# Scoring the shortest query tile four heads at a time, moving two image transfers to another queue, and fetching the first expert pair early

## The chip, the cores and the metric

The kernel runs on one core of a Trainium2 chip. It is one program; the metric is the device time of one execution in microseconds (us), and lower is better. Three executions of the kernel before took 2829.8, 2843.3 and 2840.22 us, a median of 2840.22.

## What is computed

The input is 64 images of 3 x 224 x 224 and 64 texts of 128 tokens with 192 features, all in f32. The reference, cut to what matters here:

```python
# embed: image and four copies shifted by one pixel, 16x16 patches, LayerNorm, linear
xs = concat([x] + [shift(x, s) for s in shifts], axis=1)       # 15 channels
tn = layernorm(patches(xs)) * ln_gamma + ln_beta               # [64, 196, 3840]
h = concat([tn @ W + b, txt], axis=1)                          # [64, 324, 192]

# attention: 12 heads of 16, causal, with one sink logit a head
xn = norm_scale * layernorm(h) + norm_bias
q, k, v = split_heads(xn @ W_attn + b_attn); q, k = rope(q), rope(k)
att = where(causal, q @ k.T / 4, -inf)
att = softmax(concat([sink, att], axis=-1))[..., 1:]
h = h + ((att @ v) @ W_proj + b_proj) * rezero

# soft mixture of 64 one-slot experts
xn = rms_norm(layernorm(h)) ; logits = l2(slots) * scale @ l2(xn).T
y = softmax(logits, tokens) @ xn                               # [64, 64 slots, 192]
y = gelu(y @ fc1 + fc1_bias) @ fc2 + fc2_bias                  # 192 -> 768 -> 192 per slot
h = h + softmax(logits, slots).T @ y
```

## The kernel before

The kernel has two blocks. The first runs over the 64 images, the second over the 64 experts in 32 pairs.

**First block.** The function `run` (one for each engine) goes through steps b = -3 to 64, and each step works on several images at once: the dispatch part of the mixture for image b-1 (`moe`), the attention of image b (`att`), the projections and values of image b+1 (`mid`), the embedding of image b+2 (`front`), and SP loads image b+3. There is no scheduler: the program of every engine is written out by hand in one order, and the engines meet at semaphores (class `Signal`, whose `wait` counts the batches).

A step of PE has two halves of twelve heads. In the first half `scores` computes for each head the scores of queries against keys (line 533), in three query tiles `QTILES`: 68, 128 and 128 queries against 69, 197 and 325 keys (the sink is key 0). They serve for one thing, the row maximum. DVE masks each tile in place and reduces it with a custom operation (line 1073); the negated maximum goes to `negmax`. POOL splits the maxima into three bf16 parts (`mpart`), PE turns them (`maxima`, line 600), ACT copies them to `mt`, and ACT issues a DMA (`store_maxima`, line 797) that writes them into rows of `qst`: `mt[0]` for heads 0 to 5, `mt[1]` for heads 6 to 11. In the second half `scores_t` (lines 552 to 559) computes the scores with keys on the partitions, maxima already taken off by those rows; its first head waits for `max_in[0]`, its seventh for `max_in[1]`. ACT takes the exponentials to `prob`, and `values` (line 573) multiplies by the values. Between the heads PE does the rest: embed products (line 493), square sums (506), logits (666), and late in the step the dispatch product with `disp` (714), the projection (772).

The second half of DVE's step: maximum of the dispatch logits (1096), statistics of the embedding (1103), the new hidden state `h_new` (1130), its batch-norm statistics `bn` (956, over image tokens and text, so it waits for `txt_in`), head outputs `yraw` (1059), `xhat` (1143), `disp` (1149). PE's line 714 needs `disp`.

The DMA queues: SP issues, in this order in a step, the residuals (472, 473), image b+3's rows for copy 0 (`load_image`: three inner DMAs at line 302, outer rows at 304 and 306), `h_held` (444), the stacking of q and k of image b+1 (398 to 402, 13 DMAs for part 0), the text of image b+2 (454), the stacks of parts 1 and 2, the combine weights (465), and the side columns (390). ACT issues the rows for copy 1, the inner ones early in the step and the outer rows (two DMAs of 3 x 13 rows) after `split`, ahead of the logits and of `mt[0]`. Copy 0 and copy 1 are the same image shifted by eight columns.

**Second block.** `w1` and `w2` hold four pairs of experts. SP loads the biases `b1` twice (line 1400), then the first weights pair by pair (1377, 1379), and ACT loads the second ones. DVE splits the bias into a high and a low bf16 part (1549 to 1558); PE adds it by products with `pick` (line 1437) and multiplies pair 0 (line 1444), and so on. A weight load of a later pair waits for the pair four before it.

Of the kernel before, what the change touches and what calls it, by code (L numbers as in the profile page):

```python
# [22 lines left out]
BF16 = mybir.dt.bfloat16  # L23
# [44 lines left out]
QTILES = [(0, 68), (68, 128), (196, 128)]  # L68
TTILES = [(0, TILE), (TILE, TILE), (2 * TILE, TXT)]
# [21 lines left out]
def early_fusion_kernel(nc, x, txt, gamma, beta, W, bias, nscale, nbias, Wa, ba, Wproj, bp, sinks, rezero, slots, scale,  # L91
# [7 lines left out]
    with ExitStack() as ctx:  # L99
# [5 lines left out]
        y_all = sb("y_all", [128, 2, NS, B])  # L105

        with ExitStack() as layers:
# [12 lines left out]
            late = sb("late", [128, KEYS], F32, layers)  # L120
            cos_t = sb("cos_t", [128, 2, T], F32, layers)
# [3 lines left out]
            with ExitStack() as work:  # L125
# [5 lines left out]
                xw = tmp("xw", [2 * ROWS, GRID, IMG])  # L131
                xw_cols = xw[:].rearrange("p i (j w) -> p (i j) w", w=PATCH)
                xp = tmp("xp", [DEEP, WIN, PATCHES])
                sides = tmp("sides", [INNER, 2, PATCHES])
                strips, per_strip = tmp("strips", [128, PATCHES]), tmp("per_strip", [128, 1])
                xsq = tmp("xsq", [DEEP, WIN, PATCHES])
# [232 lines left out]
                def _(sp):  # L369
# [3 lines left out]
                    def load_image(b):  # L373
# [5 lines left out]
                        if b == 0:  # L379
                            load_copy(sp, b, 1)  # L380
# [23 lines left out]
                    def prepare():  # L404
# [11 lines left out]
                        sp.wait_ge(image_cleared, 1)  # L416

# [16 lines left out]
                    def step(b, i):  # L434
# [46 lines left out]
                def _(pe):  # L481
# [39 lines left out]
                    def scores(b, i, h):  # L521
# [8 lines left out]
                        for q, bk, col in ((2, bank, 0), (0, bank + 1, 0), (1, bank + 1, QTILES[0][1] + 1)):  # L530
# [249 lines left out]
                def _(act):  # L780
# [62 lines left out]
                    def step(b, i):  # L843
# [35 lines left out]
                        if b > -3 and has(b + 3):  # L879
                            load_copy(act, b + 3, 1, inner=False)  # L880
# [54 lines left out]
                        if has(b + 3):  # L935
# [7 lines left out]
                            fn(xsq[:], xp[:], ACT.Square).then_inc(sq_ready.sem, 1)  # L943
# [9 lines left out]
                def _(dve):  # L953
# [8 lines left out]
                    def prepare():  # L962
                        for n in range(3):
                            dve.memset(spread[n], 0.0).then_inc(cleared, 1)
                        dve.memset(xw[:], 0.0)
# [82 lines left out]
                        dve.memset(late[:, 0:KEYS - 128], 0.0)  # L1048
                        dve.tensor_copy(late[:, KEYS - 128:KEYS], causal_f)
# [10 lines left out]

                    def step(b, i):
                        moe, att, front = has(b - 1), has(b), has(b + 2)
                        for h in range(NH):
                            if att:
# [5 lines left out]
                                for q, bk, col in ((2, bank, 0), (0, bank + 1, 0), (1, bank + 1, QTILES[0][1] + 1)):  # L1070
# [49 lines left out]
                        if moe:  # L1120
# [3 lines left out]
                            dve.tensor_scalar(dexp[:], dexp[:], drec[:, 0:1], None, ALU.mult).then_inc(dn_ready.sem, 1)  # L1124
                        if front:
# [217 lines left out]
        with ExitStack() as work:  # L1343
# [7 lines left out]
            w1, w2 = tiles("w1_", [128, 3, F], PAIRS), tiles("w2_", [128, 2, FC * D], PAIRS)  # L1351
# [20 lines left out]
            def _(sp):  # L1372
# [26 lines left out]
                for j in range(2):  # L1399
                    sp.dma_start(hidden[0][NS * j:NS * (j + 1)], b1).then_inc(b1_in, 16)  # L1400
# [225 lines left out]
```

## Time and profile before

| | before |
|---|---|
| runs, us | 2829.8, 2843.3, 2840.22 (median 2840.22) |
| profiled execution, us | 2829.28 |
| its span, us (first to last instruction) | 2827.5 |
| its mean granted TensorE clock | 0.963 |
| PE busy | 2508.6 us, 89% |
| PE weight loads (PEld, beside the products) | 1902.3 us, 67% |
| DVE busy | 1813.8 us, 64% |
| ACT busy | 1400.8 us, 50% |
| POOL busy | 1019.9 us, 36% |
| DMA | 360.44 MB, mean 127 GB/s |

The times are all of the same kernel; the profiled execution is one of them, with its own time, and every duration below comes from it. Busy times are sums over stages that have different limits: a loop of 64 steps, then a stretch in which weights stream in. So the shares don't say what an edit is worth; the stretch and the wait that it touches do.

### The profile page before, as it was taken

How to read it: one execution, taken by the hardware profiler on the slowest of the kernel's cores; microseconds unless marked ns; L12 is line 12 of the kernel's file. 1: busy time of each engine (PE TensorE's matmuls, PEld its weight loads, DVE VectorE, ACT ScalarE, POOL GpSimd, SP SyncE).
4: the chain of work that ended last, by engine and by line, in shares of the span. 5: the costliest groups of instructions: out<-in, count | busy, mean ns of one | idle time of the engine just before them, and what ended most of it. 6: DMA issues, size and time to landing. Idle time of an engine off the chain costs nothing. (4 is left out here: it accounts for less than half of the span.)

```text
span 2827.5 us, 73753 instructions
## 1 busy us (share of the span) xinstructions
PE 2508.6 (89%) x25454; PEld 1902.3 (67%) x25454; DVE 1813.8 (64%) x8085; ACT 1400.8 (50%) x3057; POOL 1019.9 (36%) x1891
## 2 busy tenths in 40 slices
PE   5799999999989999999999999999999997699855
PEld 4577777777777777777777777777777775355522
DVE  5477777777777777777777777777777774111133
ACT  1456666665655566655566565656656553011000
POOL 4344444444444444444444444444444441000000
PEclk8899999999999999999999999999999986799978
DMA  4344444444444444444444444444444420899988
GB/s 110 90 104 103 105 104 104 102 105 105 101 100 103 104 102 106 104 103 103 105 103 105 104 105 104 102 104 105 103 103 104 105 68 26 269 314 311 276 242 283
DMA packets 387358, 360.44 MB, mean 127 GB/s; under 512 B 38888, under 2 KB 352329, under 8 KB 386986
## 3 DMA queue, kind: packets, MB, share of 16 engines
q1 hardware_dynamic: 298966, 256.73, 34.4%
q10 hardware_dynamic: 88020, 98.99, 13.4%
q8 instruction: 204, 3.34, 0.5%
q14 instruction: 168, 1.38, 0.2%
HBM read 194.45 MB, written 40.30 MB: 83 GB/s over the span
## 5 line engine op out<-in xcount | busy, mean ns | idle before, releaser
L1073 DVE CUSTOM_DVE_ANT_0 ps<-ps,late 128x325 f32<-128x325 f32 (+2 forms) x2304 | 748.2, 395 | 7.3 <-PE ps L533 2.6
L782 ACT ACTIVATE prob<-ps 128x590 f32<-128x590 f32 x768 | 484.4, 659 | 257.9 <-PE ps L559 240.4
L493 PE MATMUL ps<-window_w,xp 120*98 120x193 f32 x2048 | 436.7, 331 | 6.0 <-DMA xp<-sides 6.0
L533 PE MATMUL ps<-kst,qst 99*128 99x325 bf16 (+2 forms) x2304 | 330.6, 253 | 61.5 <-DVE negmax L1073 60.4
L533 PEld LDWEIGHTS ps<-kst,qst 99*128 99x128 bf16 (+1 forms) x2304 | 190.7, 105 | 215.6 <-DVE negmax L1073 145.3
L1073 DVE DVE_READ_ACCUMULATOR2_ANT negmax<- 128x1 f32 (+1 forms) x2304 | 317.0, 138 | 0.0
L493 PEld LDWEIGHTS ps<-window_w,xp 120*98 120x98 f32 x2048 | 299.1, 166 | 8.9 <-issue 6.9
L1280 POOL TENSOR_TENSOR rot<-by 128x324 f32<-128x324 f32 x64 | 56.0, 875 | 667.9 <-DVE by L1179 667.9
L736 PE MATMUL ps<-xt,wqk 97*128 97x324 f32 (+1 forms) x768 | 252.9, 453 | 1.7 <-ACT xt L782 1.7
L552 PE MATMUL ps<-qst,kst 128*128 128x127 bf16 x768 | 175.3, 228 | 85.6 <-DMA qst<-mt 55.5
L573 PE MATMUL ps<-prob,vaug 128*32 128x324 f32 (+2 forms) x4608 | 237.7, 339 | 0.4 <-ACT prob L782 0.4
L782 ACT ACTIVATE xp<-xw 108x784 f32<-108x784 f32 x128 | 203.4, 1594 | 1.2 <-DMA xw<-in_x_dram 1.2
L573 PEld LDWEIGHTS ps<-prob,vaug 128*32 128x32 f32 (+1 forms) x4608 | 133.5, 111 | 88.0 <-issue 13.1
L552 PEld LDWEIGHTS ps<-qst,kst 128*128 128x128 bf16 x768 | 78.2, 102 | 159.1 <-DMA qst<-mt 81.4
L554 PE MATMUL ps<-qst,kst 102*128 102x168 bf16 x768 | 182.3, 237 | 0.0
L1059 DVE COPY yraw<-ps 128x324 f32<-128x324 f32 x192 | 93.2, 485 | 125.4 <-PE ps L573 124.9
L557 PE MATMUL ps<-qst,kst 128*128 128x128 bf16 x768 | 171.8, 224 | 0.0
L736 PEld LDWEIGHTS ps<-xt,wqk 97*128 97x128 f32 (+1 forms) x768 | 133.9, 194 | 43.7 <-issue 3.9
L1228 POOL TENSOR_TENSOR by<-rot,part 128x648 f32<-128x648 f32 (+1 forms) x128 | 138.9, 1105 | 58.9 <-ACT part L782 58.9
L559 PE MATMUL ps<-qst,kst 128*128 128x69 bf16 x768 | 149.3, 194 | 0.0
L782 ACT ACTIVATE lexp<-z 98x192 f32<-98x192 f32 (+1 forms) x192 | 69.8, 363 | 159.7 <-DVE z L1084 151.0
L556 PE MATMUL ps<-qst,kst 102*128 102x69 bf16 x768 | 148.6, 193 | 0.0
(235 smaller groups left out, 5789.2 us busy)
## 6 DMA issues: line engine op xcount, KB each, us to landing
qst<-part SPq DMA_DIRECT2D x768, 60.8 KB
w<-in_L_ffn_fc_weight_dram ACTq DMA_DIRECT2D x32, 1152.0 KB, 10.7
xw<-in_x_dram SPq DMA_DIRECT2D x195, 189.0 KB
xw<-in_x_dram ACTq DMA_DIRECT2D x189, 189.0 KB
kst<-part SPq DMA_DIRECT2D x384, 81.0 KB
w<-in_L_ffn_fc_weight_dram SPq DMA_DIRECT2D x32, 768.0 KB, 9.4
h_held<-h_new SPq DMA_DIRECT2D x64, 288.0 KB, 6.4
kst<-part SPq DMA_DIRECT2D x768, 20.2 KB
```

The costliest lines, as they stand in the source:

```text
L493: mm = pe.matmul(ps[0:TILE, BK7, half * (D + 1):(half + 1) * (D + 1)], xp[:, q, TILE * half:TILE * (half + 1)], window_w[:, q, :], start=( ...
L533: mm = pe.matmul(ps[0:nq, bk, col:col + keys], qst[i][0:MAX_ROW, h, q0:q0 + nq], kst[i][0:MAX_ROW, h, 0:keys], start=True, stop=True)
L552: pe.matmul(ps[:, bank, 0:d1], k0, q[:, 0:d1], start=True, stop=False)
L554: pe.matmul(ps[:, bank, d1:EXPC], k0[0:STACK], q[0:STACK, d1:EXPC], start=True, stop=True)
L556: pe.matmul(ps[:, bank + 1, c1 + 128:c2], k1[0:STACK], q[0:STACK, d2:T], start=True, stop=True)
L557: pe.matmul(ps[:, bank + 1, c1:c1 + 128], k1, q[:, d1:d2], start=True, stop=False)
L559: pe.matmul(ps[:, bank + 1, c2:EXPC], k2, q[:, d2:T], start=True, stop=True).then_inc(st_mm.sem, 1)
L573: mm = pe.matmul(ps[STRIP * s:STRIP * (s + 1), BK6, q0:T], vaug[i][0:nk, k, h, :], prob[0:nk, h % 8, col:col + T - q0], start=(k == 0), st ...
L736: mm = pe.matmul(ps[:, SC + g, 0:T], wqk[0:k, c, g, :], xt[0:k, c, 1:KEYS], start=(c == 0), stop=(c == 1))
L782: return nc.scalar.activation(out_, in_, f, **kw)
L1073: last = dve.tensor_tensor_reduce(out=ps[0:nq, bk, col:col + keys], in0=ps[0:nq, bk, col:col + keys], in1=late[0:nq, gone:gone + keys], sc ...
L1228: pool.tensor_tensor(rest[:, wave], rot[:, wave], part[0][:, wave], ALU.subtract).then_inc(rest_ready.sem, 1)
```

## The change

There are three edits.

*Four heads at once.* For heads 0, 4 and 8, PE first writes a causal mask into four blocks of 69 columns of a bank, by a product of `ident_b` with `short_mask`, and then adds the products of the 68-query tile for that head and the next three. DVE takes the four maxima with one `tensor_reduce` (negated) into `negmax[0:68, 0, h:h+4]`. In the other nine heads the 68-query tile is left out of `scores` and of the custom operations, which go on for the other two tiles.

*Outer rows.* The two DMAs of outer rows of copy 1 go from ACT's program to SP's, behind those of copy 0.

*First expert pair.* The image and pixel buffers (`xw`, `xp`, `xsq`) become parts of two buffers that live in both blocks. In step 62, when the last image is through them, SP loads the biases and the weights of pair 0 there; in step 63 DVE splits the bias (`split_expert_bias`), after `dexp` is scaled and before the first head output. The second block begins with pair 0 in place and loads pairs 1 to 3.

```diff
+SHORT = QTILES[0][1]
+QUAD = 4
...
+        image_store, pixel_store = sb("image_store", [128, GRID * IMG]), sb("pixel_store", [128, 2 * WIN * PATCHES])
+        first_up = image_store[:, 0:UP].rearrange("p (c f) -> p c f", c=3)
+        first_down = pixel_store[:, 0:2 * FC * D].rearrange("p (j f) -> p j f", j=2)
+        b1_whole, b1_rest = image_store[:, BIAS], pixel_store[:, BIAS]
+        b1_high, b1_low, pick = sb("b1_high", [128, F], BF16), sb("b1_low", [NS, F], BF16), sb("pick", [128, NS], BF16)
+        first_up_in, first_down_in, b1_in = (ctx.enter_context(nc.semaphore(n)) for n in ("first_up_in", "first_down_in", "b1_in"))
...
+            short_mask = sb("short_mask", [SHORT, SHORT + 1], BF16, layers)
...
                        load_copy(sp, b, 0)
-                        if b == 0:
-                            load_copy(sp, b, 1)
+                        load_copy(sp, b, 1, inner=(b == 0))
...
+                    def load_first_experts():
+
+                        xp_ready.wait(sp, B - 1)
+                        sides_ready.wait(sp, B - 1)
+                        embed_mm.wait(sp, B - 1)
+                        strips_mm.wait(sp, B - 1)
+                        for j in range(2):
+                            sp.dma_start(b1_whole[NS * j:NS * (j + 1)], b1).then_inc(b1_in, 16)
+                        sp.dma_start(first_up[:, 0:2], fc1[0:2, 0:128].rearrange("j p f -> p j f")).then_inc(first_up_in, 16)
+                        for j in range(2):
+                            sp.dma_start(first_up[NS * j:NS * (j + 1), 2], fc1[j, 128:D]).then_inc(first_up_in, 16)
+                        sp.dma_start(first_down, fc2[0:2].rearrange("j (p c) d -> p j (c d)", c=FC)).then_inc(first_down_in, 16)
...
+                        if b == B - 2:
+                            load_first_experts()
...
+                        if h % QUAD == 0:
+                            keys = SHORT + 1
+                            pe.matmul(ps[0:SHORT, bank + 1, 0:QUAD * keys].rearrange("p (h k) -> p h k", k=keys),
+                                      ident_b[0:SHORT, 0:SHORT], short_mask[:].unsqueeze(1).broadcast_to((SHORT, QUAD, keys)),
+                                      start=True, stop=False, skip_group_check=True)
+                            for n in range(QUAD):
+                                pe.matmul(ps[0:SHORT, bank + 1, n * keys:(n + 1) * keys], qst[i][0:MAX_ROW, h + n, 0:SHORT],
+                                          kst[i][0:MAX_ROW, h + n, 0:keys], start=False, stop=True, skip_group_check=True)
+                        for q, bk, col in ((2, bank, 0), (1, bank + 1, QUAD * (SHORT + 1))):
                             q0, nq = QTILES[q]
                             keys = q0 + nq + 1
...
-                        if b > -3 and has(b + 3):
-                            load_copy(act, b + 3, 1, inner=False)
...
+                        dve.memset(short_mask[:, 0:1], 0.0)
+                        dve.tensor_copy(short_mask[:, 1:SHORT + 1], causal_f[0:SHORT, 0:SHORT])
...
+                    def split_expert_bias():
+
+                        for j in range(2):
+                            dve.tensor_copy(pick[NS * j:NS * (j + 1)], ident[NS * j:NS * (j + 1), NS * j:NS * (j + 1)])
+                        dve.wait_ge(b1_in, 32)
+                        dve.tensor_copy(b1_high[:], b1_whole)
+                        dve.drain()
+                        dve.tensor_tensor(b1_rest, b1_whole, b1_high[:], ALU.subtract)
+                        dve.drain()
+                        dve.tensor_copy(b1_high[NS:128], b1_rest[NS:128])
+                        dve.tensor_copy(b1_low[:], b1_rest[0:NS])
...
+                                if h % QUAD == 0:
+                                    keys = SHORT + 1
+                                    dve.tensor_reduce(negmax[0:SHORT, 0, h:h + QUAD], ps[0:SHORT, bank + 1, 0:QUAD * keys].rearrange(
+                                        "p (h k) -> p h k", k=keys), AX.X, ALU.max, negate=True)
+                                for q, bk, col in ((2, bank, 0), (1, bank + 1, QUAD * (SHORT + 1))):
                                     q0, nq = QTILES[q]
                                     keys, gone = q0 + nq + 1, KEYS - 129 - q0
...
+                        if b == B - 1:
+                            split_expert_bias()
...
-            w1, w2 = tiles("w1_", [128, 3, F], PAIRS), tiles("w2_", [128, 2, FC * D], PAIRS)
-            b1_high = work.enter_context(nc.sbuf_tensor("b1_high", [128, F], BF16))
-            b1_low = work.enter_context(nc.sbuf_tensor("b1_low", [NS, F], BF16))
-            pick = work.enter_context(nc.sbuf_tensor("pick", [128, NS], BF16))
+            w1 = [first_up] + [t[:] for t in tiles("w1_", [128, 3, F], PAIRS - 1)]
+            w2 = [first_down] + [t[:] for t in tiles("w2_", [128, 2, FC * D], PAIRS - 1)]
...
-                for j in range(2):
-                    sp.dma_start(hidden[0][NS * j:NS * (j + 1)], b1).then_inc(b1_in, 16)
-                for n in range(PAIRS):
+                for n in range(1, PAIRS):
                     load_up(n)
-                    if n == 0:
+                    if n == 1:
                         sp.dma_start(b2_all[:], b2).then_inc(b2_in, 16)
...
-                    if n == 0:
-                        pe.wait_ge(b1_split, 1)
...
-                for n in range(PAIRS):
+                    act.dma_start(w2[p], fc2[2 * n:2 * n + 2].rearrange("j (p c) d -> p j (c d)", c=FC)).then_inc(w2_in[p], 16)
+
+                for n in range(1, PAIRS):
                     load_down(n)
...
```

The order of issues on SP, from the residuals to the first stack, before (names are target and source, x3 a repeat):

```order
L472 DMA residual_image<-h 98x384
L473 DMA residual_text<-h 128x192
L302 DMA xw<-in_x_dram 16x14x216 x3
L304 DMA xw<-in_x_dram 3x13x216
L306 DMA xw<-in_x_dram 3x13x216
L444 DMA h_held<-h_new 128x576
L398 DMA qst<-part 8x12x324
```

and now:

```order
L496 DMA residual_image<-h 98x384
L497 DMA residual_text<-h 128x192
L312 DMA image_store<-in_x_dram 16x14x216 x3
L314 DMA image_store<-in_x_dram 3x13x216
L316 DMA image_store<-in_x_dram 3x13x216
L314 DMA image_store<-in_x_dram 3x13x216
L316 DMA image_store<-in_x_dram 3x13x216
L466 DMA h_held<-h_new 128x576
L407 DMA qst<-part 8x12x324
```

Two more issues stand ahead of `h_held`, the stack of part 0 and the text, which follows that stack. On ACT, from the strips to the first `mt` DMA, before:

```order
L782 ACTIVATE strips<-ps 128x196
L782 ACTIVATE part<-by 128x648
L782 ACTIVATE part<-by 128x324
L304 DMA xw<-in_x_dram 3x13x216
L306 DMA xw<-in_x_dram 3x13x216
L782 ACTIVATE logit<-ps,beta_t 98x64 x2
L782 ACTIVATE logit<-ps,beta_t 128x64
L782 ACTIVATE mt<-ps 18x324
L797 DMA qst<-mt 3x6x324
```

and now:

```order
L814 ACTIVATE strips<-ps 128x196
L814 ACTIVATE part<-by 128x648
L814 ACTIVATE part<-by 128x324
L814 ACTIVATE logit<-ps,beta_t 98x64 x2
L814 ACTIVATE logit<-ps,beta_t 128x64
L814 ACTIVATE mt<-ps 18x324
L829 DMA qst<-mt 3x6x324
```

The two image DMAs no longer stand ahead of the `mt` DMA in ACT's program.

## Rows read from the trace of the kernel before

**Rows 1.** Busy time by stage: stretch, length, then PE, PEld, DVE, ACT, POOL busy, clock, DMA, GB/s.

```profile
100.00:2300.00 2200.00, 2045.26 (x22324) 1618.13 (x22325) 1618.77 (x7515) 1312.51 (x2880) 948.00 (x1785) 0.99 0.42 103
2409.00:2436.00 27.00, 7.40 (x32) 2.56 (x32) 5.64 (x9) 2.09 (x2) 2.87 (x4) 0.62 0.97 318
2436.00:2672.00 236.00, 221.68 (x1716) 125.70 (x1718) 39.10 (x59) 24.30 (x30) 0.00 (x0) 0.99 1.00 302
```

**Rows 2.** Timeline, PE, one step (start us, us busy, engine line operation out<-in count [idle before<-releaser]).

```profile
2067.07 0.42 PE L533 MATMUL ps<-kst,qst 99*128 99x325 bf16 x3
...
2080.51 1.48 PE L493 MATMUL ps<-window_w,xp 120*98 120x193 f32 x8
...
2082.95 0.23 PE L552 MATMUL ps<-qst,kst 128*128 128x127 bf16 x1 [0.96 <-DMA qst<-mt]
...
2088.18 0.23 PE L552 MATMUL ps<-qst,kst 128*128 128x127 bf16 x1
...
2092.57 0.85 PE L714 MATMUL ps<-disp,z 98*128 98x64 f32 x6
...
2102.61 0.42 PE L533 MATMUL ps<-kst,qst 99*128 99x325 bf16 x3
```

**Rows 3.** Waits from 500 to 2000 us (us in total, times, longest us).

```profile
DVE stat L1103 <- PE ps L493: 89.4, 42, 4.4
...
PE ps L552 <- DMA qst<-mt: 39.8, 46, 2.5
...
DVE bn L956 <- DMA h_new<-in_txt_dram: 1.3, 4, 0.5
```

**Rows 4.** Timeline, ACT's DMA issues in the step of rows 2.

```profile
2076.01 0.76 ACTq L304 DMA_DIRECT2D xw<-in_x_dram  x1
...
2079.29 0.74 ACTq L797 DMA_DIRECT2D qst<-mt  x1
...
2085.95 0.73 ACTq L797 DMA_DIRECT2D qst<-mt  x1
```

**Rows 5.** Timeline, SP's DMA issues in the step of rows 2.

```profile
2071.00 0.78 SPq L304 DMA_DIRECT2D xw<-in_x_dram  x1
...
2084.25 0.38 SPq L454 DMA_DIRECT2D h_new<-in_txt_dram  x1
```

**Rows 6.** DMA view from 2084.2 to 2086.6 us (KB each, us to landing).

```profile
h_new<-in_txt_dram SPq DMA_DIRECT2D x1, 96.0 KB, 1.9
```

**Rows 7.** Timeline, DVE in the step of rows 2.

```profile
2069.76 0.27 DVE L1073 CUSTOM_DVE_ANT_0 ps<-ps,late 68x69 f32<-68x69 f32 x1
...
2082.26 0.48 DVE L1096 TENSOR_REDUCE dmax<-ps 64x1 f32<-64x324 f32 x1
...
2087.91 0.88 DVE L956 BATCH_NORM_STATS2 bn<-h_new 98x6 f32<-98x192 f32 x3
...
2091.38 0.41 DVE L1149 TENSOR_TENSOR disp<-ps,alpha 98x128 f32<-98x128 f32 x2
```

**Rows 8.** Timeline, SP and DVE in another step.

```profile
1836.76 0.38 SPq L454 DMA_DIRECT2D h_new<-in_txt_dram  x1
...
1839.71 0.88 DVE L956 BATCH_NORM_STATS2 bn<-h_new 98x6 f32<-98x192 f32 x3
```

**Rows 9.** Timeline, PE at the start of the second block.

```profile
2421.65 0.53 PE L1437 MATMUL ps<-b_high,pick 128*64 128x384 bf16 x2 [13.01 <-DVE b_low L1558]
...
2426.11 4.50 PE L1444 MATMUL ps<-w,y_all 128*64 128x384 f32 x16 [2.56 <-DMA w<-in_L_ffn_fc_weight_dram]
...
2436.12 4.50 PE L1444 MATMUL ps<-w,y_all 128*64 128x384 f32 x16 [4.51 <-DMA w<-in_L_ffn_fc_weight_dram]
```

**Rows 10.** Timeline, DVE in the last attention step and at the second block's start.

```profile
2377.15 0.50 DVE L1059 COPY yraw<-ps 128x324 f32<-128x324 f32 x1 [2.96 <-PE ps L573]
...
2417.16 0.56 DVE L1549 CAST b_high<-hidden 128x768 bf16<-128x768 f32 x1 [6.30 <-DMA hidden<-in_L_ffn_fc_bias_dram]
```

**Rows 11.** Timeline, SP's issues of expert weights.

```profile
2418.78 8.04 SPq L1379 DMA_DIRECT2D w<-in_L_ffn_fc_weight_dram  x2
```

More of the change, by code:

```diff
@@ L942, in step @@
                                 act.wait_ge(window_done, WIN)
-                            fn(xsq[:], xp[:], ACT.Square).then_inc(sq_ready.sem, 1)
+                            fn(xsq, xp, ACT.Square).then_inc(sq_ready.sem, 1)
                     def pixels(part):
@@ L964, in prepare @@
                             dve.memset(spread[n], 0.0).then_inc(cleared, 1)
-                        dve.memset(xw[:], 0.0)
+                        dve.memset(xw, 0.0)
                         dve.drain().then_inc(image_cleared, 1)
@@ L1059, in heads_out @@
                         dve.tensor_copy(yraw[:, g, :], ps[:, BK6, 0:T]).then_inc(pv_ready.sem, 1)
+                    def split_expert_bias():
[8 more added lines that the diff above has]
+                        dve.tensor_copy(b1_low[:], b1_rest[0:NS])
+                        dve.drain()
+                        dve.tensor_tensor(b1_rest[0:NS], b1_rest[0:NS], b1_low[:], ALU.subtract)
+                        dve.drain()
+                        dve.tensor_copy(b1_low[:], b1_rest[0:NS])
                     def step(b, i):
@@ L1357, in early_fusion_kernel @@
             b2_all = tiles("b2_all", [NS, D], 1)[0]
-            w1_in, w2_in, o_out = sems("w1_in", PAIRS), sems("w2_in", PAIRS), sems("o_out", PAIRS)
-            b1_in, b1_split = (work.enter_context(nc.semaphore(n)) for n in ("b1_in", "b1_split"))
+            w1_in, w2_in = [first_up_in] + sems("w1_in", PAIRS - 1), [first_down_in] + sems("w2_in", PAIRS - 1)
+            o_out = sems("o_out", PAIRS)
             b2_in, up_mm, gelu_ready, turn_mm, turned, down_mm, pair_ready = (work.enter_context(nc.semaphore(n)) for n in (
@@ L1544, in take_out @@
                     dve.tensor_copy(pair_out[n % PAIRS][:], ps[:, 6 + n % 2, 0:D]).then_inc(pair_ready, 1)
-                for j in range(2):
-                    dve.tensor_copy(pick[NS * j:NS * (j + 1)], ident[NS * j:NS * (j + 1), NS * j:NS * (j + 1)])
-                dve.wait_ge(b1_in, 32)
-                dve.tensor_copy(b1_high[:], hidden[0][:])
-                dve.drain()
-                dve.tensor_tensor(hidden[1][:], hidden[0][:], b1_high[:], ALU.subtract)
-                dve.drain()
-                dve.tensor_copy(b1_high[NS:128], hidden[1][NS:128])
-                dve.tensor_copy(b1_low[:], hidden[1][0:NS])
-                dve.drain()
-                dve.tensor_tensor(hidden[1][0:NS], hidden[1][0:NS], b1_low[:], ALU.subtract)
-                dve.drain()
-                dve.tensor_copy(b1_low[:], hidden[1][0:NS]).then_inc(b1_split, 1)
                 for n in range(NPAIR + 1):
```

12 lines of the change are left out of this document (5 added, 7 removed).

## Prediction

> **What bounds the kernel now.** I began with the busy time by stage [rows 1]. The stretch from 100 to 2300 us is the loop over the 64 images: PE is busy 2045 of 2200 us at a clock of 0.99, the DMA engines 0.42 of it. So PE's own work plus its few waits sets the loop, and only a wait of PE, or of somebody PE then waits for, is worth money. From 2436 to 2672 us (the expert pairs) the DMA share is 1.00 at 302 GB/s: there bytes set the pace. In the 27 us ahead of the pairs PE is busy only 7.4 us although the DMA engines are at 0.97.
>
> Next, one step of the loop on PE [rows 2]. It runs from the first scores product at 2067.07 to the next step's at 2102.61: 35.54 us. At 2080.51 eight embed products start, busy 1.48 us, so PE is free at 2081.99; the first transposed scores start at 2082.95, after 0.96 us of idle time put down to the DMA of `mt` into `qst`. From there to the end of the step are 19.66 us. The list of waits over 500 to 2000 us (42 steps) says that this is the rule: PE waited 39.8 us there, 0.95 us a step [rows 3]. In the same list DVE waits for the embed products, which stand among the transposed scores (line 1103, 89.4 us): the DVE chain in the second half of a step moves with their start. And DVE's `bn` waited for the text DMA in only 4 of 42 steps.
>
> Why does `mt` land late? ACT issues two outer-row DMAs (the first at 2076.01, 0.76 us; the second follows it), then the `mt` DMA at 2079.29 [rows 4]. PE starts 3.66 us after that issue. The second `mt` DMA, at 2085.95 with no image rows before it, was in place when PE used it at 2088.18 [rows 2]: at most 2.23 us. Same tile, same size: I read the 1.4 us between as the outer rows that stand ahead in ACT's queue.
>
> **The change part by part.** The sum is made against the profiled execution, 2829.28 us (span 2827.5); the median of the runs, 2840.22, stands 0.39% above it.
>
> *Outer rows off ACT.* `mt` issued at 2079.29 lands by 2081.52 at the 2.23 us of its sister, before PE is free at 2081.99. PE's start then gains 0.96 us in this step, 0.95 on average [rows 2, 3]. Bounds: 0 (it still takes 3.66 us) and about 1.2 us, should PE also be free earlier. The Trainium skill, "DMA: Bandwidth & Descriptors", section "Issuing engines are not separate DMA queues", says that transfers issued by different engines run on the same 16 DMA engines and interleave, so that another issuer saves only sequencer time; by it `mt` would land as late as now and the loop would gain nothing. The 2.23 us against 3.66 us from one and the same issuer speak for the order within ACT's queue, but no row excludes that it was the load at that moment.
>
> *Outer rows onto SP.* Two such issues stand there already for copy 0, the first 0.78 us [rows 5]; two more take about 1.6 us with their gaps. SP issues almost without a break from the step's start until after the text, so everything behind them is 1.6 us later: `h_held`, the stack of part 0, and the text DMA. The stacks are wanted only in the next step. The text is not: issued at 2084.25, it lands 1.9 us later [rows 6], at 2086.15, and `bn` starts at 2087.91 [rows 7], so it has 1.76 us to spare. From `bn` the way goes over `xhat` to `disp`, which ends at 2091.38 + 0.41 = 2091.79, and PE wants it at 2092.57 [rows 2]: another 0.78 us. So against today's times the text may be 1.76 + 0.78 = 2.54 us late before the step gets longer; at 1.6 us late, this step can shrink by 0.94 us, almost all of the 0.96. In another step the text is issued at 1836.76 and `bn` starts at 1839.71 [rows 8]: 1.05 us to spare, 1.83 with the 0.78, and only 0.23 us is left to gain. In the 4 steps of 42 in which the text was the last already, the step would even grow by some 0.8 us. I take **0.5 us a step**, a little under the mean of the two (0.58) for those steps. Bounds: 0.2 and 0.95. Times 61 steps that hold both a load and the front work: **-30 us**, with bounds -12 and -58.
>
> *The quad.* DVE loses twelve 68x69 passes of at most 0.27 us and gains three reductions of 68x4x69 elements, nearest to the 64x324 one of 0.48 us [rows 7]: at most 3.2 - 1.4 = 1.8 us less of DVE a step. PE gets three mask products of 276 columns; the three products of a head, 591 columns, take 0.42 us [rows 2], so 0.2 each, 0.6 us at most. The short products themselves only move. What ends last before line 552 is the DMA of `mt`, then the embed products that PE runs in a fixed order. Both can come up to 1.2 us earlier (DVE's relief less PE's work) or 0.6 us later. I take **0**: the two sides cancel, and an earlier start than PE's 0.96 us would meet the late text anyway. In the first head group PE does more before the first result, which I leave in that bound.
>
> *First expert pair prefetched.* Now the first bias product waits 13.01 us for `b_low`, pair 0 then 2.56 us for its weights, pair 1 4.51 us [rows 9]. Afterwards the bias (twice 64 x 768 x 4 B = 0.39 MB) and pair 0's weights (2.36 MB from the shapes) have been fetched in step 62. Since the DMA engines are full from there to the end of the pairs, 2.75 MB at 318 GB/s, 8.6 us, is what the stage must lose [rows 1]. The upper bound takes pair 1 as coming where pair 0 comes now, less the 0.39 MB of bias ahead of it: 2426.11 - 1.2 instead of 2436.12, 11.2 us. Against it stands the split of the bias on DVE in the last attention step, ahead of the first copy of the heads' output. It takes 4.5 us from the first cast at 2417.16 to the first product at 2421.65 [rows 9, 10], and two small casts for `pick`. That copy now waits 2.96 us for PE [rows 10], so some 3 us of it show on DVE, and of those I charge 1 us to PE, whose next values come later (bounds 0 and 3). Between 8.6 and 11.2 I take the middle, 9.9; less the 1, net **-9 us**, bounds -6 and -11. The fetch in step 62 hides beside a DMA share of under a half.
>
> Sum: -30 - 9 = -39 us, so 2790 us for the profiled execution and **2801 us** on the scale of the median.
>
> **Rivals.**
> 1. *The text does not bind.* The DMAs behind the two issues close up, or SP has a gap before the text that swallows them. For it: `bn` waits for the text in 4 of 42 steps only. Against it: the two steps read, with 1.76 and 1.05 us to spare for 1.6 us. Then the whole 0.95 to 1.2 us comes in: -58 to -73, and -9: about 2765 us.
> 2. *`mt` lands no earlier*, since the outer rows still move in the same step and it was load and not queue order that made it late. Then only the experts gain: 2840 - 9 = 2831 us, no change. Against it: 2.23 us for the second `mt`, though it shares the time with stack DMAs too. The section of the Trainium skill that is named above would have it so.
> 3. *Slower: SP's queue backs up.* Place: the two new issues of SP ahead of `h_held`, the stack and the text. An issue of SP can last far longer than 0.78 us when much is outstanding: among the experts two of them took 8.04 us [rows 11]. It decides where the text comes more than 2.2 us late (the mean of 2.54 and 1.83), and to outweigh the experts, 2.35 us, that is if the pair costs over 2.35 us instead of 1.6. At 3.2 us late the loop loses 1.0 us x 61, less 9: 2892 us. Against it: the two issues that are there now show no such stretch.
> 4. *The quad costs what PE adds.* Inside the bounds above (0.6 us a step); it takes the forecast's gain away and gives 2831 us, as rival 2.
>
> **How the numbers follow.** The forecast (text limits the loop, 2801) gets 0.55; rival 1 0.18; rivals 2 and 4 together 0.16; rival 3 0.11. A measurement of this kernel can tell about 0.5%, 14 us, from no change. The forecast at its weak end (-12 and -6) is 18 us, still beyond that; I give 0.02 of it to no change. So faster 0.55 + 0.18 - 0.02 = 0.71, same 0.18, slower 0.11. The range takes in rivals 1 and 2: from 2760 (the larger ends, -73 and -9, make 2758) to 2833 (2831 and about as much again); left out is rival 3 and some of the tails.
>
> **What would show it.** In the profile after: (a) the `mt` DMA lands about 2.2 us after its issue, and the idle time of PE before the first transposed scores, 39.8 us in the waits, is nearly gone; (b) SP's text issue stands some 1.6 us later in the step, and DVE's `bn` waits for the text in most of the steps, no longer in 4; (c) PE waits for `disp` before its line of the dispatch product in many steps, where today it doesn't; (d) a step takes 35.1 us, about 0.5 less; (e) the wait of 13.01 us at the first expert bias is gone and pair 1 starts 9 to 11 us earlier against the end of the loop; (f) DVE is some 1 to 1.8 us a step less busy, with no effect on the time. It is wrong if PE still waits for `mt` at line 552 (rival 2), if `bn` never waits for the text (rival 1), or if SP's two added issues last well over 0.8 us each (rival 3).

## The result and the profile after

The changed kernel took 2809.42 us (median of 5; 2800.75 to 2817.06) against 2833.8 us of the kernel before on the same chip. The ratio is 0.990, with a 95% interval of 0.9874 to 0.9924: 1.0% faster. The time lies inside the range, 8 us above the forecast. But two more executions of the kernel before brought its median from 2840.22 to 2833.8 us, and against that the gain is 24 us, where 39 were forecast. The way there was another one than the forecast's: of the 39 us, 30 were to come from the loop, and the loop gave nothing.

The busy time by stage of the changed kernel (stretch, length, then PE, PEld, DVE, ACT, POOL busy, clock, DMA share, GB/s), against [rows 1]:

```profile
100.00:2300.00 2200.00, 2057.11 (x22475) 1651.93 (x22476) 1556.31 (x6212) 1310.13 (x2875) 930.13 (x1782) 0.99 0.40 103
2409.00:2436.00 27.00, 21.69 (x118) 9.79 (x118) 2.27 (x3) 3.72 (x4) 2.77 (x4) 0.79 0.91 308
2436.00:2672.00 236.00, 221.48 (x1740) 127.16 (x1738) 39.84 (x61) 23.52 (x29) 0.00 (x0) 0.99 1.01 307
```

DVE is 62 us less busy in the loop, 1 us a step, as the quad promised. The 27 us ahead of the pairs are no longer empty on PE. Now the waits from 500 to 2000 us of the changed kernel (us in total, times, longest), against [rows 3]:

```profile
DVE bn L986 <- DMA h_new<-in_txt_dram: 67.9, 41, 3.5
...
PE ps L605 <- DVE yraw L1091: 13.3, 15, 2.1
PE ps L584 <- DMA qst<-mt: 12.5, 30, 1.3
...
PE ps L746 <- DVE disp L1203: 3.4, 21, 0.2
```

PE's wait for the maxima DMA fell from 39.8 to 12.5 us. In its place DVE's `bn` waits for the text in 41 of 42 steps, 67.9 us; before it was 1.3 us in 4 steps. What DVE does behind `bn` is late in turn, and PE waits there for `yraw` (the copy of the heads' output) and `disp`, which it did not before.

The timeline of one step of the changed kernel, 35.12 us long, shows the chain, against [rows 2, 5, 7] (start, busy, engine, line, operation, out<-in, count, idle before and its releaser):

```profile
2107.18 0.28 PE L556 MATMUL ps<-short_mask,ident_b 68*68 68x276 bf16 x1
...
2113.08 0.70 SPq L314 DMA_DIRECT2D image_store<-in_x_dram  x1
2113.83 0.70 SPq L316 DMA_DIRECT2D image_store<-in_x_dram  x1
...
2119.79 0.81 ACTq L829 DMA_DIRECT2D qst<-mt  x1
...
2120.62 1.48 PE L517 MATMUL ps<-window_w,pixel_store 120*98 120x193 f32 x8
2122.09 0.23 PE L584 MATMUL ps<-qst,kst 128*128 128x127 bf16 x1
...
2126.06 0.65 SPq L476 DMA_DIRECT2D h_new<-in_txt_dram  x1
...
2128.31 0.88 DVE L986 BATCH_NORM_STATS2 bn<-h_new 98x6 f32<-98x192 f32 x3 [1.38 <-DMA h_new<-in_txt_dram]
...
2131.78 0.41 DVE L1203 TENSOR_TENSOR disp<-ps,alpha 98x128 f32<-98x128 f32 x2
...
2132.24 0.88 PE L746 MATMUL ps<-disp,z 98*128 98x64 f32 x6 [0.16 <-DVE disp L1203]
```

SP's two added issues last 0.70 us each. The maxima are in place when PE is free, 14.91 us after the step's start (15.88 in the step read before). The text is issued 18.88 us after the start (17.18 before), lands 2.2 us later, and `bn` starts at that moment. From `bn` to `disp` and PE's line 746 the step runs almost without slack; between them DVE waits 0.95 us for POOL. It is a good step, since its text came after 2.2 us. In another one, which began at 1072.89, the DMA view gives 3.9 us for the same DMA:

```profile
h_new<-in_txt_dram SPq DMA_DIRECT2D x1, 96.0 KB, 3.9
```

and the timeline of DVE and PE shows what follows:

```profile
1096.17 0.88 DVE L986 BATCH_NORM_STATS2 bn<-h_new 98x6 f32<-98x192 f32 x3 [3.53 <-DMA h_new<-in_txt_dram]
1097.35 0.46 DVE L1091 COPY yraw<-ps 128x324 f32<-128x324 f32 x1
...
1097.96 1.21 PE L605 MATMUL ps<-prob,vaug 128*32 128x324 f32 x24 [2.11 <-DVE yraw L1091]
...
1103.66 2.20 PE L605 MATMUL ps<-prob,vaug 128*32 128x324 f32 x24
...
1113.23 0.28 PE L556 MATMUL ps<-short_mask,ident_b 68*68 68x276 bf16 x1
```

That step took 40.34 us. `yraw` stands behind `bn` on DVE, so the late text also holds the values of the heads up. But PE's wait of 2.11 us is less than half of the 5.2 us by which this step is longer than the good one. Most of the rest is the clock. In one stretch of this step (same columns as in the busy time by stage above) the granted clock is 0.50, which is 1.2 GHz; the good step has 1.00 from its start to its end, 2.4 GHz:

```profile
1099.36:1106.18 6.82, 6.82 (x63) 5.13 (x62) 1.73 (x7) 3.49 (x5) 0.00 (x0) 0.50 0.28 72
```

In it the 24 products at 1103.66 take 2.20 us; before the clock fell, at 1097.96, as many took 1.21 us. By my estimate the 6.82 us at half the clock hold 3.4 us less work of PE. Of the 61 steps from image 1 to image 61, eight have such a fall. Each of them has a wait of PE for `yraw` of 1.35 to 2.21 us, and the clock falls during that wait or at most 1.4 us after it. These eight steps take 38.59 us on the mean, the other 53 take 35.26 us. The kernel before has three falls, each behind a wait of 1.43 to 2.50 us for the maxima: 38.93 us, against 35.51 us for the other 58. So the steps at full clock did become shorter, by 0.25 us or 15 us in all, and the falls took that back: they add 26.6 us, where they added 10.3 us before. That the wait brings the fall is read from this order in the traces; not every wait of that length is followed by one.

At the second block, against [rows 9], PE reads:

```profile
2409.03 0.53 PE L1485 MATMUL ps<-b_high,pick 128*64 128x384 bf16 x2 [0.74 <-PEq L135]
...
2410.86 4.08 PE L1492 MATMUL ps<-image_store,y_all 128*64 128x384 f32 x16
...
2418.95 4.09 PE L1492 MATMUL ps<-w,y_all 128*64 128x384 f32 x16 [3.00 <-DMA w<-in_L_ffn_fc_weight_dram]
```

The wait of 13.01 us is gone, pair 0 starts 15.3 us and pair 1 17.2 us earlier, though the block begins only 0.35 us earlier (SP's first issue at 2408.99 against 2409.34).

### The profile page after: what moved, and what is told of

Same layout as the page of the kernel before. It is cut to its first block and busy times, and to the rows that moved or that the text cites. A ratio compares the mean times of both kernels' runs of the same rounds, so it can differ in the third digit from the quotient of the medians.

```text
span 2807.6 us, 72797 instructions
## 1 busy us (share of the span) xinstructions
PE 2518.3 (90%) x25646; PEld 1934.3 (69%) x25646; DVE 1749.3 (62%) x6743; ACT 1400.1 (50%) x3057; POOL 1001.1 (36%) x1891
## 5 line engine op out<-in xcount | busy, mean ns | idle before, releaser
L1125 DVE CUSTOM_DVE_ANT_0 ps<-ps,late 128x325 f32<-128x325 f32 (+1 forms) x1536 | 610.1, 457 | 17.7 <-PE ps L565 17.4
L517 PE MATMUL ps<-window_w,pixel_store 120*98 120x193 f32 x2048 | 436.1, 330 | 5.9 <-DMA pixel_store<-sides 5.9
L565 PE MATMUL ps<-kst,qst 99*128 99x325 bf16 (+1 forms) x1536 | 303.3, 280 | 30.3 <-DVE negmax L1125 30.1
L517 PEld LDWEIGHTS ps<-window_w,pixel_store 120*98 120x98 f32 x2048 | 298.6, 165 | 24.3 <-issue 6.8
L605 PE MATMUL ps<-prob,vaug 128*32 128x324 f32 (+2 forms) x4608 | 240.5, 342 | 29.1 <-DVE yraw L1091 25.1
L605 PEld LDWEIGHTS ps<-prob,vaug 128*32 128x32 f32 (+1 forms) x4608 | 139.7, 112 | 115.9 <-issue 24.2
L1125 DVE DVE_READ_ACCUMULATOR2_ANT negmax<- 128x1 f32 x1536 | 212.5, 138 | 0.0
L814 ACT ACTIVATE pixel_store<-image_store 108x784 f32<-108x784 f32 x128 | 202.8, 1589 | 0.4 <-DMA image_store<-in_x_dram 0.4
L565 PEld LDWEIGHTS ps<-kst,qst 99*128 99x128 bf16 x1536 | 116.4, 99 | 114.7 <-DVE negmax L1125 71.1
L616 PE MATMUL ps<-wv,xt 97*128 97x192 f32 (+3 forms) x768 | 147.7, 327 | 0.0
```

The lines of the kernel that those rows point to most:

```text
L517: mm = pe.matmul(ps[0:TILE, BK7, half * (D + 1):(half + 1) * (D + 1)], xp[:, q, TILE * half:TILE * (half + 1)], window_w[:, q, :], start=( ...
L565: mm = pe.matmul(ps[0:nq, bk, col:col + keys], qst[i][0:MAX_ROW, h, q0:q0 + nq], kst[i][0:MAX_ROW, h, 0:keys], start=True, stop=True)
L605: mm = pe.matmul(ps[STRIP * s:STRIP * (s + 1), BK6, q0:T], vaug[i][0:nk, k, h, :], prob[0:nk, h % 8, col:col + T - q0], start=(k == 0), st ...
L616: mm = pe.matmul(ps[0:nk, (BK6, BK6, BK4)[t], D * (t % 2):D * (t % 2) + D], xt[0:k, c, k0:k0 + nk], wv[0:k, c, :], start=(c == 0), stop=(c ...
L814: return nc.scalar.activation(out_, in_, f, **kw)
L1125: last = dve.tensor_tensor_reduce(out=ps[0:nq, bk, col:col + keys], in0=ps[0:nq, bk, col:col + keys], in1=late[0:nq, gone:gone + keys], sc ...
```

## The experiments

In this table the loop stretch is the time from PE's first scores product of image 1 to that of image 63, the last: 62 steps, by PE's timeline. The two waits are those of PE for `mt` and of DVE's `bn` for the text, from 500 to 2000 us. The next column is from that of image 63 to the first product of pair 0, the one after it from there to pair 31. The last two go by the granted clock in the trace: the number of steps from image 1 to image 61 in which it falls to 0.50, and the mean length of the others. (In the step of image 62 it falls in every kernel.) All columns but the ratio come from one profiled execution; its time stands beside the median of all. The kernel before ran anew beside each group of kernels, and each ratio goes by the runs beside it.

| kernel | ratio to before, 95% interval | profiled / median, us | loop, us | PE for mt | bn for text | to pair 0 | pairs 0 to 31 | falls | other steps, us |
|---|---|---|---|---|---|---|---|---|---|
| before | 1 | 2829.28 / 2833.8 | 2212.6 | 39.8 | 1.3 | 72.1 | 245.4 | 3 | 35.51 |
| the change | 0.9899 (0.9874 to 0.9924) | 2809.42 / 2809.42 | 2213.0 | 12.5 | 67.9 | 55.1 | 244.8 | 8 | 35.26 |
| e1_experts_only | 0.9821 (0.9796 to 0.9845) | 2786.99 / 2781.86 | 2190.0 | 28.0 | 4.0 | 57.2 | 244.6 | 0 | 35.28 |
| e2_text_early | 0.9754 (0.9727 to 0.978) | 2760.38 / 2760.38 | 2171.6 | 14.4 | 0.5 | 55.4 | 241.0 | 0 | 34.98 |
| e3_rows_act_late | 0.9716 (0.9689 to 0.9742) | 2756.85 / 2754.15 | 2159.8 | 5.7 | 12.9 | 55.4 | 242.7 | 0 | 34.81 |
| e4_rows_back | 0.9816 (0.979 to 0.9843) | 2779.38 / 2778.85 | 2188.9 | 38.3 | 1.3 | 55.4 | 237.7 | 2 | 35.20 |
| e5_rows_aligned | 0.9811 (0.9778 to 0.9844) | 2781.79 / 2782.27 | 2169.1 | 13.0 | 9.8 | 71.5 | 245.7 | 1 | 34.91 |
| e6_experts_off32 | 0.9914 (0.9882 to 0.9946) | 2824.12 / 2812.1 | 2218.9 | 38.0 | 3.3 | 56.9 | 247.5 | 5 | 35.47 |
| e7_late_and_early | 0.9673 (0.964 to 0.9707) | 2749.8 / 2740.8 | 2153.5 | 5.2 | none listed | 55.1 | 240.5 | 0 | 34.68 |
| e8_no_quad | 0.9717 (0.9683 to 0.975) | 2753.7 / 2753.98 | 2158.5 | 11.5 | none listed | 57.1 | 241.0 | 0 | 34.79 |
| e9_experts_gap | 0.9762 (0.9737 to 0.9787) | 2778.11 / 2766.58 | 2176.3 | 17.7 | 9.1 | 57.2 | 248.2 | 0 | 35.05 |
| e10_late_early_gap | 0.9664 (0.9641 to 0.9688) | 2739.05 / 2738.69 | 2147.8 | 4.3 | none listed | 55.4 | 242.6 | 0 | 34.63 |
| e11_rows_sp_alone | 0.9983 (0.9965 to 1.0002) | 2825.0 / 2829.4 | 2213.9 | 25.8 | 37.5 | 72.0 | 237.8 | 3 | 35.51 |
| e12_rows_sp_aligned | 0.9944 (0.9921 to 0.9967) | 2835.55 / 2821.49 | 2217.4 | 9.9 | 66.8 | 69.8 | 249.6 | 7 | 35.30 |

**e1_experts_only.** Of the change only the prefetch; quad and outer rows undone:

```diff
-                        load_copy(sp, b, 1, inner=(b == 0))
+                        if b == 0:
+                            load_copy(sp, b, 1)
...
-                        if h % QUAD == 0:
...
-                        for q, bk, col in ((2, bank, 0), (1, bank + 1, QUAD * (SHORT + 1))):
+                        for q, bk, col in ((2, bank, 0), (0, bank + 1, 0), (1, bank + 1, QTILES[0][1] + 1)):
...
+                        if b > -3 and has(b + 3):
+                            load_copy(act, b + 3, 1, inner=False)
```

> The kernel before with the prefetch of the first expert pair alone. In the changed kernel's profile the second block begins at 2409.0 us, as before (2409.3), and ends 20 us earlier. Theory 1: the whole gain of the change comes from the experts, and the loop gives nothing; then this kernel stands at 0.990 to 0.993 of the kernel before. Theory 2, the sum of the forecast: the experts give 9 us, the loop the rest; then 0.997.

0.9821: better than the whole change, and outside both expectations. The loop, whose instructions are those of the kernel before, had become 22.6 us shorter. Neither theory had that; it is taken up at e5.

**e2_text_early.** On the changed kernel; the text moved past four of SP's issues:

```diff
                         for slot in range(SLOTS):
                             for e in range(SE):
...
+                                if text and n == 6:
+                                    text()
+                                n += 1
```

> The changed kernel with the text DMA issued ahead of the last four stack issues of part 0 on SP, about 2.9 us earlier. Theory 1: in the changed kernel the late text eats the 0.97 us a step that the earlier maxima DMA gives; then DVE's wait for the text is gone, a step takes 34.7 to 34.9 us, and the time is about 0.971 of the kernel before (50 to 60 us less than the changed kernel). Theory 2: something else paces the second half of a step (the copies of the head outputs, the values); then it stays at 0.99.

0.9754. DVE's wait for the text is gone (0.5 us) and the loop is 41 us shorter than the change's, with nothing moved but one DMA issue. That shows that the late text is what ate the gain. In its profile no step has a fall of the clock, where the change's has eight; those added 26.6 us, and the steps at full clock are 0.28 us shorter, some 17 us (the step of image 62 is 3 us longer). It is less than the expected 50 to 60 us; PE still waits 14.4 us for `mt` there.

**e3_rows_act_late.** On the changed kernel; the outer rows of copy 1 on ACT, behind the first maxima DMA:

```diff
                             store_maxima(b, i, 0)
+                        if b > -3 and has(b + 3):
+                            load_copy(act, b + 3, 1, inner=False)
```

> The changed kernel with the outer rows of copy 1 back on ACT, but right behind the first maxima DMA. Maxima are early and SP is as before. Theory 1: 0.970 to 0.975 of the kernel before, the step 34.7 to 35.0 us. Theory 2: 1.5 us of issuing on ACT delay the exponentials there and with them PE's transposed scores; then 0.98 to 0.99.

0.9716, as theory 1 had it: the maxima go first in ACT's queue, and SP's queue is not longer than it was.

**e4_rows_back.** On the changed kernel; the outer rows of copy 1 at their old place on ACT:

```diff
                             split(b + 1, 1, p2_ready)
+                        if b > -3 and has(b + 3):
+                            load_copy(act, b + 3, 1, inner=False)
```

> The changed kernel with the outer rows of copy 1 back at their old place on ACT: the quad and the experts remain. PE waits again for the maxima DMA, the text is on time. Theory 1: the quad is worth nothing, so the time is that of the kernel with the experts alone, within 0.2%. Theory 2: the quad's relief of DVE (over 1 us a step) sets the pace; then 0.97 or less.

0.9816 against 0.9821 of the experts alone: where PE waits for `mt` the quad is worth nothing. It also says what the outer rows on SP cost in the changed kernel: 0.9899 against 0.9816, some 23 us. In the profiles that is the falls of the clock, two here, which add 5.0 us, and eight there, which add 26.6; the steps at full clock differ by 0.06 us, 4 us in all.

**e5_rows_aligned.** The kernel before with two gaps, and nothing else. The image buffer `xw` moves by 32 bytes in each partition, to a multiple of 64, and all that stands behind it by 64:

```diff
+                tmp("gap0", [128, 8])
                 xw = tmp("xw", [2 * ROWS, GRID, IMG])
+                tmp("gap1", [128, 8])
```

> The kernel before with nothing but two gaps of 32 bytes, ahead of the image buffer xw and behind it, so that xw begins at a multiple of 64 bytes in each partition, as image_store does in the changed kernel (before it lay at 32 modulo 64). In the kernel with the experts alone the loop was 22 us shorter, though its instructions are those of the kernel before, and PE's first transposed scores, which wait for the maxima DMA, began 0.34 us earlier. Theory A: the address makes the image rows quicker, and the maxima DMA behind them: about 20 us, 0.992 to 0.994. Theory B: something else in the layout or the prefetch does it; then 0.998 to 1.002.

0.9811, more than twice the expected gain, from 64 bytes a partition that nobody reads. The queue view from 500 to 2000 us (packets, MB, share of 16 engines) of the kernel before has for ACT's queue

```profile
q10 hardware_dynamic: 35532, 28.21, 8.7%
```

and of the aligned one

```profile
q10 hardware_dynamic: 35859, 28.45, 8.2%
```

A share of 8.7% of 16 engines over 1500 us is 2088 us, 59 ns a packet on the mean of all packets of that queue; 8.2% is 55 ns. The outer rows drain sooner, and the maxima behind them. By the packet records the last row on that queue ends 1.8 us after the issue of the `mt` DMA before and 1.2 us after it here (means of the same steps), and PE's wait for `mt` falls from 39.8 us to

```profile
PE ps L554 <- DMA qst<-mt: 13.0, 23, 1.4
```

The quicker packets and the shorter wait are shown; why a packet is quicker is not.

**e6_experts_off32.** e1 with image_store moved by 32 bytes; what stands behind it moves by 64:

```diff
-        image_store, pixel_store = sb("image_store", [128, GRID * IMG]), sb("pixel_store", [128, 2 * WIN * PATCHES])
+        sb("gap0", [128, 8])
+        image_store = sb("image_store", [128, GRID * IMG])
+        sb("gap1", [128, 8])
+        pixel_store = sb("pixel_store", [128, 2 * WIN * PATCHES])
```

> The kernel with the experts alone (0.982), with image_store moved by 32 bytes, so that the image rows lie at 32 modulo 64 again. Theory A: it loses some 20 us and stands at 0.988 to 0.991; what is left is what the prefetch gives by itself, 25 to 30 us. Theory B: it stays at 0.982.

0.9914, theory A. ACT's queue has the share of the kernel before again, 8.7%, and PE waits 38.0 us for `mt`. So the loop's gain in e1 was the address of the image buffer: the move by 64 of all behind it went with a gain in e5 and with a loss here, so it is not that. The profiled execution is the slowest of its seven, with five falls of the clock behind waits for the maxima, so its loop of 2218.9 us is long for this kernel; the medians give the loss, 0.9821 to 0.9914. What is left, 24 us (15 to 33 by the interval), is the prefetch together with the buffers that it moves besides (e9).

**e7_late_and_early** (the edits of e3 and e2 together) and **e8_no_quad** (the same without the quad):

> The changed kernel with both cures together: outer rows of copy 1 on ACT behind the first maxima DMA, and the text ahead of the last four stack issues of part 0. In the kernel with the rows behind the maxima the text still lands at 19.77 us of a step and holds DVE up (bn at 20.03, 5.33 us after the start of the transposed scores, against 5.0 without the wait). Theory: another 0.3 us a step, 15 to 20 us: 0.965 of the kernel before. Rival: what remains is PE's own work, and it stays at 0.971.

> The same kernel as e7_late_and_early without the quad: the 68-query tile is scored and reduced head by head, as before the change. Theory: with the maxima and the text out of the way PE's own order ends last before the transposed scores, and there the quad is worth the 0.2 us by which PE's last embed products end earlier (14.72 against 14.94 us of a step): the kernel without it is 12 us slower. Rival: the quad is worth nothing there either, within 0.2%.

0.9673 and 0.9717. The list of waits from 500 to 2000 us in e7 has the text no more, and for the maxima

```profile
PE ps L592 <- DMA qst<-mt: 5.2, 10, 1.3
```

The two cures add up to a little less than expected. Without the quad it is 13 us slower. The two intervals overlap, as they share the runs of the kernel before, but the runs themselves hardly do (2739.18 to 2749.8 us against 2749.09 to 2760.87): the quad does pay, once PE hardly waits for the maxima and not for the text.

**e9_experts_gap** (e1) and **e10_late_early_gap** (e7), each with a gap ahead of the other buffers:

```diff
+                tmp("gap0", [128, 8])
                 sides = tmp("sides", [INNER, 2, PATCHES])
```

> The kernel with the experts alone, with a gap of 32 bytes ahead of the buffer sides, so that all buffers behind it (text, h_held, the stacks) lie modulo 64 as in the kernel before, while image_store stays at a multiple of 64. The kernel before with its image buffer aligned came to 0.981 with a step of 34.96 us; the experts alone, equally aligned, to 0.982 with 35.28 us, though the experts save 15 us ahead of the first pair. Theory A: the other buffers' addresses cost those 0.3 us a step, and with the gap both gains add: 0.974 to 0.977. Theory B: something else in the prefetch costs it; then it stays at 0.982.

> The same gap in e7_late_and_early (0.967). There no image rows stand ahead of the first maxima DMA, and PE's own order ends last before the transposed scores. Theory A: the addresses act through that queue alone, so nothing changes, within 0.2%. Theory B: they act on other waits as well; then 0.963 or less.

0.9762 and 0.9664. The prefetch moves the buffers behind the image and pixel buffers as well (the text, `h_held`, the stacks); the gap puts them back to their old place modulo 64. In e9 the 0.6% between e1 and it is their addresses, theory A (why they count, no run shows); against e5 (0.9811) the experts add some 14 us, though the two intervals touch. In e10 the gap changes nothing that the intervals can tell: with no image rows ahead of the maxima PE waits 5.2 and 4.3 us for them, and the addresses have little left to act on. Its 2738.69 us is the fastest median of the study, 3.4% under the kernel before, and e7 without the gap is not told from it.

**e11_rows_sp_alone.** The kernel before with the outer rows on SP, nothing else; **e12_rows_sp_aligned** the same with the gaps of e5:

```diff
-                        if b == 0:
-                            load_copy(sp, b, 1)
+                        load_copy(sp, b, 1, inner=(b == 0))
...
-                        if b > -3 and has(b + 3):
-                            load_copy(act, b + 3, 1, inner=False)
```

> The kernel before with the second part of the change alone: outer rows of copy 1 issued by SP. The forecast's term: 0.989 (30 us). Theory after the profile of the change: the text lands about 2.4 us after an issue that is 1.6 us later, DVE's bn starts when it lands, and a step ends 14 us after that; the 0.97 us of the earlier maxima is eaten: 0.998 to 1.003.

> The kernel before with its image buffer aligned (0.981) and outer rows of copy 1 issued by SP. Theory: the text sets the step here as well, whatever the rows' address: the alignment's gain is lost again, 0.995 to 1.000. Rival, the forecast's reading: the maxima come earlier and the text costs less than that; then 0.981 or less.

0.9983, and 0.9944, just under the theory's 0.995. The part on which 30 us of the forecast rested is worth 5 us by itself, with no change inside the interval. The waits of e11 from 500 to 2000 us show that it failed on both sides:

```profile
DVE bn L953 <- DMA h_new<-in_txt_dram: 37.5, 35, 3.1
...
PE ps L551 <- DMA qst<-mt: 25.8, 49, 1.6
```

The text is late, but the maxima are not early either: two thirds of PE's wait for them are left. On the mean of the steps in that window PE's transposed scores start 15.48 us into a step, against 15.82 before, and `bn` at 21.26 against 20.85. On the aligned kernel the same move costs 1.3% (0.9811 to 0.9944): the waits of that kernel from 500 to 2000 us show the text in the place of the maxima, and seven steps have a fall of the clock, where e5 has one.

```profile
DVE bn L955 <- DMA h_new<-in_txt_dram: 66.8, 41, 3.5
...
PE ps L553 <- DMA qst<-mt: 9.9, 28, 0.9
```

## Why the prediction was right, and where it was wrong

The time came out near the forecast by luck, for its terms did not: the loop was to give 30 us of the 39 and gave none, and the 24 us measured came in part from an address that no term had. By its own steps:

- *The maxima land in 2.23 us without rows ahead of them, before PE is free.* Half right. PE's wait went from 39.8 to 12.5 us in the changed kernel, but there the image buffer is aligned as well. With the rows moved and nothing else (e11) 25.8 us of the wait are left, and PE starts 0.34 us earlier in the step, not 0.95; the alignment on top (e12) makes it 9.9 us. The order inside ACT's queue does count: e3 and e4 issue the same rows on ACT, behind the maxima and ahead of them, and PE waits 5.7 and 38.3 us. It is not all: what else holds the maxima up in e11 is not settled, and for that part rival 2, load, is not ruled out. The Trainium skill, "DMA: Bandwidth & Descriptors", section "Issuing engines are not separate DMA queues", named in the prediction, says that another issuer saves only sequencer time. The runs stand between that and the forecast: another issuer took 14 us off PE's wait in e11 and 26 us in the changed kernel (against e4), and in e3 ACT is still the issuer and 33 us are gone. The sequencer time that the page speaks of is what the text paid with: what ACT no longer issues, SP must.
- *The text comes 1.6 us later and limits the loop.* The mechanism was right, its size wrong, and with it the step that failed: "I take 0.5 us a step". Measured alone the move gave 0.9983, where the forecast had 0.989, and a step at full clock takes 35.51 us with it and without. The text issue did come 1.5 us later in the changed kernel (18.9 against 17.4 us after the step's start, on the mean of the steps from 500 to 2000 us). But I let it land after 1.9 us, from one DMA of one step. The DMA view gives a median of 2.0 before and 2.3 after, and now every step has to wait for it, the bad ones as well (3.9 us and a step of 40.34 us). Two steps of 42 were too few for the mean of a maximum: where a wait comes last in some steps and not in others, its average is above what the typical step says. I also followed the text only to `disp`; the copy `yraw`, which stands between, held PE for 13.3 us. And I priced a wait of PE by its own length. In the changed kernel the eight steps in which the clock falls at such a wait are 3.3 us longer than the others, and they add 16 us more than the falls of the kernel before, all that the other steps had won (15 us).
- *The experts give 9 us.* Too low. From the last attention step to pair 0 the way is 15 to 17 us shorter in every kernel with the prefetch than in the kernel before (55.1 to 57.2 against 72.1; the other three without it have 69.8 to 72.0), and the pairs after it are not longer: 237.7 to 248.2 us with it, 237.8 to 249.6 without. The stretch was taken as one in which only bytes count, since the DMA share is 1.00; then pair 31 should have moved by 8.6 us only. It moved by more: from image 63 to pair 31 the way is 299 us on the mean of the ten kernels with the prefetch and 316 us on that of the four without, though single profiles vary by 12 us. So the share did not mean that. Why the same DMA engines have the weights there in time anyway isn't settled.
- *The split of the bias costs 1 us.* It was not measured by itself; whatever it costs is already inside the 15 to 17 us.
- *The quad is worth 0.* Right where PE waits for `mt` (e4); it is worth 13 us where PE hardly does and the text is early (e7 against e8).
- *Left out.* The change also moves the image buffer from 32 modulo 64 bytes to a multiple of 64 (by the sizes of the buffers ahead of it), which no line of the diff says. Alone that is worth 1.9% (e5), more than the whole change gained. In the changed kernel the late text hides most of it: with the rows on SP the alignment takes 0.9983 to 0.9944, some 11 us. The buffers behind it move by 32 modulo 64 too, and that costs 0.6% where it was measured (e9 against e1).

So the change is a gain from the prefetch and from an address, less a loss at SP: with the rows left where they were it would have stood at 0.982 (e4). Rival 3 had the place of the loss, but not its form: the two added issues lasted 0.70 us each, no queue backed up, and the plain 1.5 us was enough.

## What to carry to other kernels

A transfer that is taken off one queue lands ahead of something on another; look up what has the least slack there, and take its landing time from many steps, not from one. Before two things on one queue are parted, try their order: against their old place, the rows behind the maxima (e3) gained 28 us, where the rows on SP cost 23 us. Price a wait of PE with what the clock does behind it: waits of 1.35 to 2.21 us went with steps 3.3 us longer. And where an edit moves buffers, measure the move alone, or the edit gets the credit or the blame for an address.

## What the hardware showed unexpectedly

Rows of 864 bytes that DMAs write at a pitch of 896 bytes bring the mean of ACT's queue to 59 ns a packet when the buffer begins at 32 modulo 64 bytes in its partition, and to 55 ns when it begins at a multiple of 64 (each row begins 4 bytes further on); moved back by 32 bytes they are at the old share of 8.7% again. Those 4 ns a packet, in a queue that a wait stands behind, went with 1.9% of the whole kernel; how much of it the other queue's rows add was not tried. By the packet records of the two traces, ACT's packets of 864 bytes take 61 ns before and 55 ns aligned in the median; those of SP, which go into the same buffer, take 40 ns in both. The Trainium skill, "DMA: Bandwidth & Descriptors", section "How a descriptor splits into AXI transactions", says of reads that a transaction must start at a multiple of 256 bytes, so that a transfer which starts elsewhere fetches bytes that it does not use. Here the reads start where they did, and the address that moved is the one written in SBUF, so that rule is not shown to be the reason; the runs tried two addresses only and don't show which boundary it is.

A short wait of PE cost more than its own length. In the changed kernel's trace the granted clock went from 1.00 to 0.50 at eight waits of 1.35 to 2.21 us, and 24 products that took 1.21 us took 2.20 us at the lower clock.
